# Moving the three-column spill add of a causal convolution from the vector engine to GpSimd

## What was changed

The add of the spilled columns is made by POOL, in the same round as the convolution of that tile, ahead of the decay product in POOL's queue; POOL waits for the tile's last tap first. The vector engine no longer waits for its last tap to make the add, and waits, once a group, for the add that reads the spilled columns before it clears them.

```diff
@@ POOL, at the head of a round
+                if 0 <= n + LEAD - 1 < UNITS and (n + LEAD - 1) % 16 < CONV and n + LEAD - 1 >= 16:
+                    tile = n + LEAD - 1
+                    g, j = tile // 16, tile % 16
+                    pool.wait_ge(conv_read, CONV * g + j + 1)
+                    first, rest = xbc[:, g % 2, j, 0:SPILL], xbc[:, 1 - g % 2, j, GROUP:GROUP + SPILL]
+                    nc.gpsimd.tensor_tensor(first, first, rest, ALU.add).then_inc(spilt, 1)
                 if inside(i, 16, m + 1, UNITS):
                     sc, sq = (m + 1) // 4, (m + 1) % 4
                     pool.wait_ge(exp_done, n + 2)
@@ vector engine
                     if j == 0:
+                        if g >= 2:
+                            v.wait_ge(spilt, CONV * (g - 1))
                         nc.vector.memset(xbc[:, g % 2, :, GROUP:GROUP + SPILL], 0.0).then_inc(spill_clear, 1)
...
-                    if g:
-                        v.wait_ge(conv_read, conv + 1)
-                        first, rest = xbc[:, g % 2, j, 0:SPILL], xbc[:, 1 - g % 2, j, GROUP:GROUP + SPILL]
-                        nc.vector.tensor_tensor(first, first, rest, ALU.add).then_inc(spilt, 1)
```

## What the kernel has to compute

```python
xBCzA = jnp.einsum('bld,ed->ble', input_, in_proj_w)
xBC = xBCzA[..., :CONV_DIM]
xt = jnp.transpose(xBC, (0, 2, 1))
y = jax.lax.conv_general_dilated(xt, conv1d_weight, (1,), [(KSIZE - 1, 0)],
                                 feature_group_count=CONV_DIM, ...)
xBC = jax.nn.silu(jnp.transpose(y + conv1d_bias[None, :, None], (0, 2, 1)))
...
y_ssm = ssd_chunk_scan(x_in * dt[..., None], -dt, Bm, Cm, CHUNK)
```

## The kernel as it stood

| | |
|---|---|
| median of 3 runs | 833.28 us (831.4 to 834.17) |
| profiled execution | 827.57 us, span of its slowest core 825.8 us |
| mean granted TensorE clock of that core | 0.890 |
| TensorE busy | 650.4 us (79% of the span) |
| vector engine busy | 601.8 us (73%) |
| ScalarE busy | 369.3 us (45%) |
| POOL busy | 322.4 us (39%) |
| POOL, decay times `cb` (L682), 128 times | 170.4 us, 1354 ns each |
| vector engine, convolution taps (L736), 144 times | 108.0 us, 750 ns each |

### Its profile

How to read it: one execution, slowest core, us unless ns; L and a number is a source line. 1 busy time by engine, 2 the same in 40 slices (tenths; PEclk the granted TensorE clock), 3 DMA queues, 4 the chain that set the end, 5 groups by cost and what they waited for, 6 DMA issues and landing times. The chain is left out here.

```text
span 825.8 us, 14385 instructions; the slowest of 8 cores (816.8 to 825.8 us)
## 1 busy us (share of the span) xinstructions
PE 650.4 (79%) x5258; PEld 511.4 (62%) x5258; DVE 601.8 (73%) x1227; ACT 369.3 (45%) x661; POOL 322.4 (39%) x275
## 2 busy tenths in 40 slices
PE   2825797969988899798988529997799786668993
PEld 2723574657766667576666427886688664447882
DVE  0679689995999959996778548786696565736555
ACT  0435475635755466654654314432478411223220
POOL 0060057535664456654687513000264322502331
PEclk9999899987988899987999757999799767769998
DMA  8200000001000000000400050000432000000000
GB/s 254 75 13 28 1 13 5 13 11 36 13 12 3 12 10 14 13 6 10 128 15 19 8 169 0 1 1 1 147 119 93 9 2 0 1 5 1 1 1 26
DMA packets 35701, 26.60 MB, mean 32 GB/s; under 512 B 18232, under 2 KB 32244, under 8 KB 35376
## 3 DMA queue, kind: packets, MB, share of 16 engines
q1 hardware_dynamic: 31360, 21.43, 8.9%
q10 hardware_dynamic: 4272, 4.26, 1.9%
HBM read 24.35 MB, written 1.31 MB: 31 GB/s over the span
## 5 line engine op out<-in xcount | busy, mean ns | idle before, releaser
L682 POOL TENSOR_TENSOR mix_decay<-mix_decay,mix_cb 128x512 f32<-128x512 f32 x128 | 170.4, 1354 | 45.6 <-ACT mix_cb L620 27.2
L736 DVE SCALAR_TENSOR_TENSOR mix_xbc<-mix_ps_proj,keep_conv_w,mix_xbc 128x512 f32<-128x512 f32 x144 | 108.0, 750 | 7.4 <-ACT mix_xbc L641 3.1
L613 ACT ACTIVATE mix_decay<-mix_ps_decay 128x1024 f32<-128x1024 f32 x64 | 65.6, 1025 | 58.9 <-PE mix_ps_decay L475 56.8
L73 PE MATMUL mix_ps_proj<-keep_x_hi,keep_w_hi 128*128 128x512 f32 x128 | 65.1, 509 | 28.6 <-PEq L67 15.6
L431 PE MATMUL mix_ps_misc<-mix_decay,mix_x_blocks 128*32 128x128 f32 x1024 | 43.3, 289 | 25.8 <-ACT all_u L658 14.3
L816 DVE TENSOR_TENSOR mix_state<-mix_state,mix_sums 64x256 f32<-64x256 f32 x64 | 45.6, 712 | 16.3 <-PE mix_ps_off L559 15.0
L74 PE MATMUL mix_ps_proj<-keep_x_lo,keep_w_hi 128*128 128x512 f32 x128 | 55.3, 432 | 0.0
L75 PE MATMUL mix_ps_proj<-keep_x_hi,keep_w_lo 128*128 128x512 f32 x128 | 55.0, 430 | 0.0
L73 PEld LDWEIGHTS mix_ps_proj<-keep_x_hi,keep_w_hi 128*128 128x128 f32 x128 | 26.8, 210 | 44.2 <-DVE mix_xbc L736 19.9
L641 ACT ACTIVATE mix_xbc<-mix_ps_proj,keep_conv_b,keep_conv_w 128x512 f32<-128x512 f32 x48 | 37.3, 777 | 36.1 <-PE mix_ps_proj L75 36.1
L696 POOL TENSOR_TENSOR mix_d_over_dt<-mix_d_over_dt,keep_d_row 128x64 f32<-128x64 f32 x16 | 5.1, 321 | 121.8 <-DVE mix_d_over_dt L800 121.8
(11 more groups left out here) (391 smaller groups left out, 1915.7 us busy)
## 6 DMA issues: line engine op xcount, KB each, us to landing
sum_gu_raw<-w_gate_up SPq DMA_DIRECT2D x8, 512.0 KB, 4.0
keep_mov<-parts_scratch SPq DMA_DIRECT2D x192, 4.0 KB
steps_w_raw<-w_projT ACTq DMA_DIRECT2D x2, 1024.0 KB, 9.1
steps_xT<-xT SPq DMA_DIRECT2D x4, 512.0 KB, 16.8
mix_x_res<-x SPq DMA_DIRECT2D x16, 128.0 KB, 2.1
sum_d_raw<-w_down SPq DMA_DIRECT2D x8, 256.0 KB, 4.3
keep_stat<-parts_scratch SPq DMA_DIRECT2D x96, 8.0 KB
mix_x_in<-xT SPq DMA_DIRECT2D x2, 512.0 KB, 4.2
```

The source lines that it names most:

```text
L73: nc.tensor.matmul(out, l_hi, r_hi, start=first, stop=False)
L613: nc.scalar.activation(decay[:, m % 2], ps_decay[:], ACT.Exp).then_inc(exp_done, 1)
L682: mm = nc.gpsimd.tensor_tensor(d4[:, t], d4[:, t], cb[:, sc % 2, g:g + 1, :].broadcast_to([P, 8, Q]), ALU.mult)
L736: mm = nc.vector.scalar_tensor_tensor(to, ps_proj[:, tile % 2], conv_w[:, j, 3 - d:4 - d], to, ALU.mult, ALU.add)
```

## Expected

The vector engine paced the chunks before; the change makes a serial loop through POOL, TensorE and vector engine. Nine chunks times about 4.3 us give 39, from 833.3 to about 870, taken as 867 us for overlap, range 845 to 890.

## On the chip

New time over old: 1.082, so slower.

The changed kernel takes 901.56 us (median of 4 runs, 901.3 to 902.17) against 833.72 us (831.4 to 834.35): a ratio of 1.082, 95% interval 1.0798 to 1.0842. That is 68 us more; 867 us were forecast, within 845 to 890.

A forecast was written before the change was run, and what follows sets the result against it.

The forecast's parts named there:

- the vector engine paces these chunks: Mixer, groups 1 to 3, nine chunks of four units: vector engine busy 25.81 of 26.76 us and 25.02 of 25.94 us.
- its adds are worth 17.3 us: The 36 adds leaving the vector engine cost 17.3 us there, 480 ns each on average.
- POOL had been running ahead: POOL's decay products ran far ahead of the convolutions; now round 1's starts some 5.5 us later, round 2's some 9.
- the slack of 2 to 4 us: Slack before TensorE takes the next unit; too small to hold decay products starting some 5.5 and 9 us later.
- one serial loop of about 9.4 us: Convolution end, POOL's add and products, TensorE's unit and state matmuls, state update, convolution: about 9.4 us, twice a chunk.
- the two other rounds of a chunk: The round with the output projection and that of the assembling and turning were taken at about 6 us each.
- The sum: A chunk takes 30 to 31.5 us against 26; nine times about 4.3 us give 39, leading to about 870.
- overlap: The vector engine's stretched operations can overlap the new idle time, so 867 us was taken instead of about 870.
- The other side: POOL waits only while TensorE would idle anyway; the vector engine's 17.3 us come out, about 820 us; chance of faster 0.06.

## Looking back

### Why the prediction was wrong in its size and right in its cause

The main cause of the loss is the order in POOL's queue: the decay product of the next unit stands behind POOL's wait for the end of the convolution. With that wait alone, the add still on the vector engine, the kernel took 904.8 us against 833.3; the changed kernel took 901.6. With the same adds on POOL but behind the product, it took 829.8.

**That the vector engine paces these chunks, and that its adds are worth 17.3 us.** Right. It was busy 25.02 us of a 25.94 us chunk. Without any add the kernel took 816.1 us, 17.1 less. Its busy time fell by 11.1 us only, so that the two sizes agree so closely may be chance.

**That POOL had been running ahead, and that the slack of 2 to 4 us would not hold the shift.** Right. TensorE's unit matmuls waited 22.6 us for the product before and 175.4 us after.

**That the rounds with the state update become one serial loop of about 9.4 us, twice in a chunk.** Right within a tenth on average: the eighteen turns, from one convolution to the next, had a mean of 9.95 us, 10 us more than forecast over all of them. There are two kinds. In six turns TensorE ran the state matmuls in 1.09 us, as before, and they took 9.0 to 9.4 us. In the other twelve these matmuls took 1.3 to 2.0 us, and the turns 9.9 to 11.2. In one of the twelve TensorE, after 2.77 us of waiting, did the unit matmuls in 1.07 us and the state matmuls in 1.97, at a granted clock of 0.51, the 1.2 GHz level. Before, the same took 0.64 and 1.09 at a clock of 1.00, the 2.4 GHz level. That is 1.3 us in such a turn, of which the prediction had 0.2. POOL's add, taken at 0.3 us, had a median of 0.57. The two stretches by window (length, busy TensorE, its loads, vector engine, ScalarE, POOL, clock, DMA), first of the changed kernel:

```profile
248.20:251.20 3.00, 2.99 (x26) 2.27 (x28) 0.00 (x0) 0.90 (x2) 0.00 (x0) 0.51 0.20 48
```

```profile
218.70:220.00 1.30, 1.30 (x20) 1.12 (x18) 1.26 (x5) 1.05 (x3) 0.57 (x2) 1.00 0.06 11
```

The Trainium skill, page "TensorE: Matmul & The Clock Gate", section "HAM oscillation — how this bites in real kernels", describes such a loop, whose waits between bursts make each burst start at the lower clock. This trace agrees in the twelve turns (0.51, 0.52 and 0.54 in the three read by window), and not in the six whose state matmuls took 1.09 us, one of them at a clock of 1.00 after 2.88 us of waiting.

**That the two other rounds of a chunk, the one with the output projection and the one of assembling and turning behind it, take about 6 us each.** This step failed. It counted their vector work and took them to be free of the new wait. But the product that POOL makes in the last round of a chunk waits for a convolution too, and TensorE's first unit of the next chunk is late by it. Behind that unit stand the sums, the tanh and the turned output that the vector engine needs: in the chunk at 268.73 us they cost it 4.1 us of idle time, and the round of assembling and turning took 9.3 us (8.0 in its counterpart before). From the last convolution of a chunk to the second of the next it took 14.1 us on average, and not 12. With POOL's wait alone, the add still on the vector engine, it took 14.0 us; with that wait taken out of the last round of each chunk it took 12.0 us, and the kernel 890.6 us and not 904.8. Six such stretches of 2 us are 12 us.

**The sum.** This step alone doesn't account for the miss. The prediction's four rounds add up to 30.8 us a chunk; it used 30.3 against 26 before, and 4.3 us times nine, 39. Over the nine chunks the means were 33.1 against 24.9, about 74 us between the two profiled executions. Of the 35 us between 39 and 74, the failed step has 10, net of the rounds that ran shorter than 6 us. The loop's turns have another 10. The 26 us taken for the chunk before were those of one group, and the mean of all nine was 24.9, which has 10 more. Using 30.3 for 30.8 has the rest. Then 833.3 and 39 make 872 and not 870, and taking the end result down to 867 for overlap had no row behind it and went the wrong way.

**The other side, that POOL would wait only for time in which TensorE idled anyway, about 820 us.** It didn't happen. What comes near it is the same add behind the product, 829.8 us, and even there the vector engine got back 3.5 of its 17.1 us.

### What to carry to other kernels

An operation that moves to a less busy engine takes its wait along, and in an in-order queue the wait holds up everything behind it. Ask what that engine had been running ahead with and who consumes it, and put the operation behind that work: here the place in the round decided 72 us, and a second add of the same size, ahead of the product too, cost about 5. When a new wait closes a loop over several engines, go through every round of the period with the late arrival in it, not only those with the obvious chain.

### What the runs showed of the hardware

In these traces the vector engine and POOL stretch each other's instructions where those of the vector engine have both inputs in SBUF, and the one that starts second is the one stretched. The three-column add on the vector engine had a mean of 480 ns before (161 at the least, 2056 at the most), with POOL's products running; with POOL made to wait for the convolution it took 160 to 164 each time. The stretch then moved to the vector engine's next operation, the product of tanh and convolution, with a mean of 1393 ns against 793 before:

```profile
L762 DVE SCALAR_TENSOR_TENSOR mix_xbc<-mix_th,mix_xbc 128x512 f32<-128x512 f32 x48 | 66.9, 1393 | 10.9 <-ACT mix_th L631 10.9
```

In the changed kernel it was POOL's add that came second, beside that operation, with a median of 571 ns; in the kernel with two such adds the second, right behind the first, had a mean of 188. The convolution taps, with one input in PSUM, kept a mean of 750 or 751 ns in each of these kernels. The Trainium skill, page "SBUF — State Buffer", section "Who interferes with whom", says that vector instructions with two SBUF inputs contend with POOL instructions that read SBUF, and that "Issue order, not op shape, decides who blocks"; both agree with these rows.

So moving the adds to the other engine saved little of their time here. Left out, they gave 17.1 us; moved behind the product, 3.5.
